# Value matmuls of two key tiles issued together in the attention units of layer 1

### What is the reference?

```python
def cross_attn(x, ctx, qw, kw, vw, ow, ob):
    q = linear(x, qw).reshape(Bq, Nq, H, DH)            # H = 16, DH = 16
    k = linear(ctx, kw).reshape(Bq, Nk, H, DH)
    v = linear(ctx, vw).reshape(Bq, Nk, H, DH)
    sim = jnp.einsum('bihd,bjhd->bhij', q, k) * scale
    attn = jax.nn.softmax(sim, axis=-1)
    out = jnp.einsum('bhij,bjhd->bihd', attn, v).reshape(Bq, Nq, D)
    return linear(out, ow, ob)

x = cross_attn(layernorm(x, ln1_g, ln1_b), layernorm(x, ln1_g, ln1_b), ...) + x     # Nk = 512
x = cross_attn(layernorm(x, ln2_g, ln2_b), context, ...) + x                        # Nk = 1601
x = geglu_ff(layernorm(x, ln3_g, ln3_b), ff1_w, ff1_b, ff2_w, ff2_b) + x
```

### What was edited?

The values of tiles k-2 and k-1 are issued together, behind the scores of every even tile from k = 2 on; the tile or tiles that are left over are done at the unit's end (one in a cross unit, behind the pair of tiles 10 and 11; in a self unit, the pair of tiles 2 and 3). `pe1` holds three tiles of four exponentials instead of two, so ScalarE may run one tile further ahead of the values. To make room on chip, `nm2`, a small tile of maxima, is placed over `half`, `qst` and their neighbours, which hold scratch of earlier stages.

```diff
+PE_SLOTS = 3 * G
...
-        nm, nm2 = place("nm", [P, 16], F32), place("nm2", [P, 16], F32)
+        nm = place("nm", [P, 16], F32)
...
         qst, qall = place("qst", [P, 2, 16], F32), place("qall", [P, 2, 16], F32)
+        nm2 = place("nm2", [P, 16], F32, at[0] - 128)
...
-        pe1 = place("pe1", [P, 8, NQ], F32)
+        pe1 = place("pe1", [P, PE_SLOTS, NQ], F32)
...
-                    mm = pe.matmul(ps[span(32 * i, 32), VALUE_BANK, :], v, pe1[:, (tile + i) % 8, :],
+                    mm = pe.matmul(ps[span(32 * i, 32), VALUE_BANK, :], v, pe1[:, (tile + i) % PE_SLOTS, :],
...
                     if now in ROWS_AT:
                         max_rows1(ROWS_AT[now])
-                    if k:
+                    if k and k % 2 == 0:
+                        values1(u, k - 2)
                         values1(u, k - 1)
                     for key in side_at(now):
                         side(key)
...
-                values1(u, nk - 1)
+                for k in range((nk - 1) // 2 * 2, nk):
+                    values1(u, k)
...
-                        if i == 0 and now >= 2:
-                            sc.wait_ge(s["pv1_done"], now - 1)
-                        sc.activation(pe1[:, n % 8, :], ps[:, SCORE_BANKS[n % SCORE_DEPTH], :], ACT.Exp) \
+                        if i == 0 and now >= 3:
+                            sc.wait_ge(s["pv1_done"], now - 2)
+                        sc.activation(pe1[:, n % PE_SLOTS, :], ps[:, SCORE_BANKS[n % SCORE_DEPTH], :], ACT.Exp) \
```

### What did one profiled run look like?

One profiled execution on the slowest core, in us unless ns is written; L12 is line 12 of the kernel. 1 busy time (PEld: TensorE's weight loads), 2 busy tenths in 40 slices (PEclk: granted clock), 3 DMA queues, 4 the chain that ended last, 5 costly groups with the idle time before them and its releaser, 6 DMA issues.

```text
span 2845.2 us, 36135 instructions
## 1 busy us (share of the span) xinstructions
PE 2565.1 (90%) x11964; PEld 1580.5 (56%) x11964; DVE 2128.4 (75%) x3882; ACT 1299.1 (46%) x2340; POOL 288.9 (10%) x168
## 2 busy tenths in 40 slices
PE   4699998999989999899999557888999999999988
PEld 3577876877767787677777412322222333333226
DVE  3798876888877888768887487788887776867743
ACT  0133333333342333523334145666677666766771
POOL 2695002000020000100000100000000000000000
PEclk7799999999999999999999778999999999999999
DMA  8000402001020010120000343352413122212101
GB/s 271 8 8 4 149 12 106 18 7 42 12 96 27 4 42 15 41 78 8 7 0 11 126 148 115 99 143 67 116 56 90 48 51 64 65 34 64 50 1 39
DMA packets 133512, 166.59 MB, mean 59 GB/s; under 512 B 40920, under 2 KB 102108, under 8 KB 133088
## 3 DMA queue, kind: packets, MB, share of 16 engines
q1 hardware_dynamic: 133376, 164.84, 19.0%
HBM read 104.51 MB, written 64.75 MB: 59 GB/s over the span
## 4 chain that ended last, share of the span: by engine, by line
PE 73%; DVE 19%; issue 3%; ACT 2%; SPq 1%; DMA 1%; DVEq 0%; POOL 0%; ACTq 0%; POOLq 0%
PE ps L1173 7%; PE ps L1146 6%; DVE nmp L1785 6%; PE ps L1189 5%; DVE nm L1785 3%; PE ps L949 3%; PE ps L903 3%; PE ps L934 3%; PE ps L938 3%; PE ps L950 3%; PE ps L936 3%; PE ps L951 3%; PE ps L935 3%; PE ps L937 3%; PE ps L953 3%; PE ps L952 3%
## 5 line engine op out<-in xcount | busy, mean ns | idle before, releaser
L1406 ACT ACTIVATE pe<-ps 128x512 f32<-128x512 f32 x1088 | 595.1, 603 | 354.9 <-PE ps L1189 352.9
L1248 ACT ACTIVATE pt<-ps 128x512 f32<-128x512 f32 x416 | 248.7, 598 | 874.0 <-PE ps L938 817.3
L1785 DVE TENSOR_REDUCE nmp<-ps 128x1 f32<-128x401 f32 x1024 | 510.6, 566 | 170.3 <-PE ps L1146 169.9
L1146 PE MATMUL ps<-ks,qs 96*128 96x401 bf16 (+1 forms) x1280 | 425.1, 357 | 88.7 <-DVE nm L1785 35.3
L1565 DVE TENSOR_TENSOR acc<-acc,pt 128x512 f32<-128x512 f32 x384 | 272.6, 710 | 209.1 <-ACT ph L1249 202.0
L1189 PE MATMUL ps<-qs,ks 104*128 104x512 bf16 x1088 | 414.2, 389 | 13.0 <-ACT pe L1406 10.7
L1146 PEld LDWEIGHTS ps<-ks,qs 96*128 96x128 bf16 x1280 | 125.7, 98 | 358.4 <-DVE nmp L1785 216.9
L1507 DVE TENSOR_REDUCE nmp<-ps 128x1 f32<-128x402 f32 x512 | 271.2, 567 | 26.3 <-PE ps L879 25.9
L1567 DVE TENSOR_TENSOR pl<-pt,ph 128x512 fp32r<-128x512 f32 x416 | 290.2, 698 | 0.0
L1249 ACT ACTIVATE ph<-ps 128x512 fp32r<-128x512 f32 x416 | 246.7, 593 | 0.0
L1189 PEld LDWEIGHTS ps<-qs,ks 104*128 104x128 bf16 x1088 | 105.1, 99 | 237.2 <-ACT pe L1406 138.5
(11 more groups left out here) (227 smaller groups left out, 4010.8 us busy)
## 6 DMA issues: line engine op xcount, KB each, us to landing
ks<-stack_kx SPq DMA_DIRECT2D x64, 364.0 KB, 6.4
stack_kx<-stk SPq DMA_DIRECT2D x48, 416.0 KB
abuf<-scr_a SPq DMA_DIRECT2D x32, 256.0 KB, 2.6
ks<-stack_k SPq DMA_DIRECT2D x64, 112.0 KB, 3.8
vc<-values_x SPq DMA_DIRECT2D x16, 416.0 KB, 8.4
stack_q<-stg SPq DMA_DIRECT2D x48, 128.0 KB
stack_k<-stg SPq DMA_DIRECT2D x48, 128.0 KB
qs<-stack_q SPq DMA_DIRECT2D x16, 384.0 KB, 5.0
```

The source lines that it names most:

```text
L1146: pe.matmul(bank(CHUNK_BANKS[slot % CHUNK_DEPTH], kn), qs[0:MROW, u % QSLOTS, i, span(P * q, P)], keys(u, i, MROW, k0, kn), start=True, st ...
L1406: sc.activation(pe1[:, n % 8, :], ps[:, SCORE_BANKS[n % SCORE_DEPTH], :], ACT.Exp) \
L1785: dve.tensor_reduce(dst, ps[:, o, 0:m], AX.X, ALU.max, negate=True).then_inc(s["c_free"], 1)
```

### How fast was the old version?

| quantity | value |
|---|---|
| time, median of 3 | 2859.2 us (2858.96 to 2868.27) |
| the profiled execution: its own time | 2847.16 us |
| its span in the trace | 2845.2 us |
| PE busy | 2565.1 us (90%) |
| DVE busy | 2128.4 us (75%) |
| ACT busy | 1299.1 us (46%) |
| chain that ended last | PE 73%, DVE 19%, issue 3%, ACT 2% |

### Did it help?

The kernel now needs 2.3% more time.

The changed kernel takes 2920.15 us (median of 3, 2916.81 to 2925.66) against 2859.2 us before: ratio 1.0226, 95% interval 1.0198 to 1.0255 (the two medians alone give 1.0213). It is slower by about 61 us. The range of the prediction ended at 2894.

What follows compares the result with a forecast made beforehand. The prediction took VectorE, starved behind double blocks, to limit pairs without side work. Cross units lose 2.1 us each, 34 us in 16; 24 us given back leaves about +10 us: 2868 us, range 2836 to 2894.

Steps and rivals of the forecast that it cites:

- That VectorE would turn the change into a loss: Cross units: three chunk banks leave VectorE idle about 1.1 us behind a double block; slower by over 0.5% got 0.42.
- The saved switch, 0.18 us a block: Value blocks on TensorE: each block that disappears saves about 0.18 us; 112 blocks, about 20 us.
- A pair without side work, from 6.0 to 6.4 or 6.5 us: Cross units: such a pair of tiles becomes limited by VectorE; three of six pairs, at 0.45 us lost each.
- A pair with side work behind it, 0.6 us lost: Cross units: 1.1 us of side work following the double block costs the pair about 0.6 us; 1.5 of six pairs.
- A pair with side work between its tiles only, 0.1 us gained: Cross units: a pair whose side work falls between its tiles gains 0.1 us; 1.5 of six pairs.
- 24 us given back by last pairs and self units: Last pairs of cross units, with few chunks, and the short self units: an estimated 24 us off the loss.
- The gross loss of 34 us: All 16 cross units: 2.1 us lost in each, 34 us together, before anything is given back.
- The way to the other side, 2838 us: VectorE catches up in the chunk-free last tile and side-work tiles, only saved switches count; faster by over 0.5% got 0.28.

### Why was the prediction wrong?

The main cause: a doubled value block (the values of two key tiles issued together) with side work (projections, transposes and feed-forward of other batches) right behind it keeps TensorE away from the scores that ScalarE waits for and the chunks that VectorE reduces for about 3 us (2.89 us at full clock in one stretch), and three PSUM banks of scores and three of chunks don't carry ScalarE and VectorE over that. They idle (3.69 and 3.36 us in one such stretch), TensorE then waits, for VectorE above all (1.59 us there), and its clock drops to half. With the pairs moved by one tile where that keeps them clear of the side work (12 of 96 doubled blocks with side work behind them) the kernel took 2852.36 us, with the pairs as changed (45 of 96) 2920.15 us, and with the pairing alone undone 2859.97 us.

- **That VectorE would turn the change into a loss: right.** The prediction weighed a saved switch of TensorE against a VectorE that is fed too seldom, and put the loss first. With the pairing undone and all else kept the kernel was level with before (ratio 1.0014), and with VectorE relieved in both kernels (each reduction over half of its columns) the pairs cost 21 us where they had cost 61.
- **The saved switch, 0.18 us a block: right.** A doubled block takes 1.86 us from its first matmul to the next score in the changed kernel against 2 x 1.0, so 0.14 less where the prediction had 0.08, and to this come the 0.10 ahead of a block. (The row it read, 13 entries in 1.96 us, is a block that the maximum rows cut into.) With VectorE relieved, units without side work were 0.7 to 1.3 us shorter with pairs, for six blocks 6 x 0.18 = 1.1. The Trainium skill, page "TensorEngine Tiling (Array Packing)", section "Key Properties", says that TensorE is drained when the tiling mode changes, as it does between full-width scores and the 32-column value matmuls. The traces agree in that a switch costs time, about 0.2 us for one block by the figures above; how much of it is a drain no run shows. In the units without side work the saving is not seen in the time, since VectorE sets the pace.
- **A pair without side work, from 6.0 to 6.4 or 6.5 us: nearly.** It went from 5.97 to 6.25 us with ten chunks and from 6.45 to 6.74 with eleven, so up by 0.3 where the prediction had 0.45. VectorE idles 1.34 us per pair where it had idled 2 x 0.48.
- **A pair with side work behind it, 0.6 us lost, and one and a half of the six pairs of a cross unit: both too small.** The source has 45 such blocks in 96, 2.8 a unit, and six of six in each of five units, since the feed-forward projections stand on every second tile, the same ones as the pairs, or on nearly every tile. One unit with six lost 4.8 us even at full clock, 0.8 a pair, and the other four lost 9 to 11 us, with the clock down in each.
- **A pair with side work between its tiles only, 0.1 us gained, and one and a half of the six pairs of a cross unit: gain too small, count too large.** The source has ten in 96. A unit with four of them went from 47.7 to 43.9 us at full clock, about 1 us a pair.
- **The clock: missing from the sum.** The granted clock was 1.00 in the rows the prediction rests on, and it was left so. The changed kernel spends 71.7 us of its cross units at half clock (1.2 GHz), the kernel before 10.2. Two units of one schedule, one of them with 13.7 us at half clock, differ by 5.5 us; at that rate the 61.5 us that came to it in the cross units cost about 25 us (an estimate), more than a third of the loss. TensorE's busy time in these units, for the same matmuls, grew by 28.5 us, which fits. The drops follow stretches in which TensorE waited for VectorE (1.37 and 1.59 us), and with VectorE relieved they are all but gone from these units (3.4 us), so the clock adds to what the starvation costs and is no cause beside it. The Trainium skill, page "TensorE: Matmul & The Clock Gate", section "A second HAM failure mode: psum-queue depth-cycling", tells of a kernel that cycles through PSUM banks and idles briefly between groups of matmuls until the clock swings between half and full; the trace agrees with that, as in one unit the granted clock was half, full, half, full and half again within 27 us.
- **24 us given back by last pairs and self units: this is the step that failed most.** It rested on no row. The self units took 310.5 us against 305.3, with 61.4 us at half clock against 44.4, so they gave nothing back; with VectorE relieved they gave back 1.2 us. The last pairs are not measured apart from their units. The gross loss of 34 us was close to what the cross units lost without the clock's part, 62 - 25 = 37 us, in part by luck, since its counts and prices were off in both directions: the forecast's own prices with the source's counts (41 pairs without side work, 45 with it behind, 10 with it between) give 44. With the 24 taken off, the forecast fell to +10.
- **The way to the other side, 2838 us: not seen.** It asked VectorE to catch up in tiles with side work. VectorE has work of its own there (results of the side work, 0.80 and 0.69 us in one stretch, ahead of its reductions), and falls further behind.

What stays open: how the 21 us that remain with VectorE's reductions halved divide. Across the cross units of those two kernels the pairs raised TensorE's waits for chunks that VectorE had not reduced from 8.1 to 18.4 us, its waits for scores that ScalarE had not taken from 9.9 to 14.2 us, and brought 8.9 us in which side work waited for VectorE to empty its one bank, so VectorE seems to have the larger part; no run relieved ScalarE alone. Open, too, is why the self units became slower (305.3 to 310.5 us, and 318.0 with the values issued behind the odd tiles of every unit).

### What carries over to other kernels?

Before a producer's detours are joined to save switches, compare the longest detour with what its consumers have queued, not the mean share of busy time: here about 1.4 us of work in three banks stood against 3 us of values and side work. Count where the joined block meets other fixed work by going through the schedule, unit by unit; a period of two against another period of two meets always or never. And a tight lockstep cost twice here, since TensorE, which waited more, was also given the lower clock just when it had the long block to do.

### What did the runs show of the hardware?

- TensorE's granted clock fell to half without any long pause: ahead of the first drop in a unit with six doubled blocks before side work its longest wait was 1.69 us, and ahead of the next two it was busy for 1.61 and 1.50 of 3.00 us. The same doubled block then took 3.22 us where it takes 1.92.
- VectorE's reductions of 401 columns follow one another at about 0.48 us (eleven in 5.40 us), though one is 0.567 us long. Cutting them, and those of the self units, to half their columns took 124 us off the kernel before, whose VectorE was busy 75% of the span and whose page gives only 19% of the chain to it: the share in the chain was no measure of what a faster VectorE was worth.
